# One attention layer: the gathering stage joined to the attention loop, its output added by VectorE

### Which function is being tuned?

```python
top_v, top_i = jax.lax.top_k(gate_scores, 2)
gate_probs = jax.nn.softmax(top_v, axis=-1)
...
out = jnp.einsum('ebsd,bse->bsd', eo, comb)          # two expert rows per token
x = x + jnp.tanh(g_ffn[1]) * out
...
q = (x @ Wq).reshape(B, L, H, hd).transpose(0, 2, 1, 3)     # x: its layer norm
kv = (ctx @ Wkv).reshape(B, Lc, 2, H, hd).transpose(2, 0, 3, 1, 4)
q = _rmsnorm(q, q_gamma)
k = _rmsnorm(k, k_gamma)
attn = jax.nn.softmax(jnp.einsum('bhld,bhmd->bhlm', q, k) * scale, axis=-1)
out = jnp.einsum('bhlm,bhmd->bhld', attn, v)
x = x + jnp.tanh(g_xattn[2]) * (out.transpose(0, 2, 1, 3).reshape(B, L, D) @ Wproj)
```

### Which lines change?

`combine_project` and the attention loop of this layer become one loop, `gathered_attention`, which runs from step -11 to step 34. GpSimd gathers the rows of tile k+11 in step k, between its folds. VectorE adds the rows of tile k+10 in step k. Normalisation and queries of a block of four tiles are spread over the steps. Values of this layer and keys and values of the next are made in the steps before 0. The gated output is taken from PSUM and added to x by one VectorE instruction, in place of ScalarE's copy and GpSimd's addition. Weights are turned through two PSUM banks in place of three.

Besides, `top_two` and `slot_lists` become one stage, `choose_slots`, in which ScalarE takes over one product of each half, the routing shares are computed behind the lists, and this layer's keys and their sums of squares are made by TensorE and ScalarE. The roots of the keys' norms and the clearing of the attention's buffers move to the head of the experts' stage. Roots of the joined loop are taken as exp(-0.5 ln), without a reciprocal. ScalarE's table loads are placed by hand.

```diff
-def combine_project(nc, t, d, layer, later):
+def gathered_attention(nc, t, d, layer, gate_at):
...
+    R, LEAD, ADD = 16, 11, 10
+    TURN, ROWS = (0, 1), 6
+    UNITS = {-11: 3, -10: 3, -9: 3, -8: 3, -7: 3, -6: 4, -5: 3, -4: 3, -3: 2, -2: 2, -1: 1}
...
+        @block.gpsimd
+            for k in range(-LEAD, NT + 2):
+                if 0 <= k < NT:
+                    fold_once(k)
+                    fold_again(k)
+                if 1 <= k <= NT:
+                    heads(k - 1)
+                if k + LEAD < NT:
+                    gather(k + LEAD)
...
+        @block.tensor
+            for k in range(-LEAD, NT + 2):
+                if 1 <= k <= NT:
+                    weigh(k - 1)
+                if k >= 2:
+                    output(k - 2)
+                if 1 <= k <= NT:
+                    turn_share(k - 1)
+                if 0 <= k < NT:
+                    turn(k)
+                for j in units(k):
+                    unit(j)
+                if 0 <= k + 2 < NT:
+                    score(k + 2)
+                if block_at(k, 4) is not None:
+                    turn_query(block_at(k, 4))
+                if block_at(k, 1) is not None:
+                    turn_rows(block_at(k, 1))
+                if block_at(k, 2) is not None:
+                    query(block_at(k, 2))
...
+        @block.scalar
+            for k in range(-LEAD, NT + 2):
+                if 1 <= k <= NT:
+                    widen(k - 1)
+                    keep_heads(k - 1)
+                if block_at(k, 5) is not None:
+                    keep_query(block_at(k, 5))
+                if block_at(k, 1) is not None:
+                    root(block_at(k, 1))
+                if block_at(k, 2) is not None:
+                    keep_rows(block_at(k, 2))
+                if block_at(k, 3) is not None:
+                    square(block_at(k, 3))
+                if 0 <= k < NT:
+                    keep_turned(k)
+                for j in units(k):
+                    keep_unit(j)
+                if 0 <= k + 1 < NT:
+                    exponent(k + 1)
+                if block_at(k, 1) is not None:
+                    centre(block_at(k, 1))
+                if block_at(k, 3) is not None:
+                    root_query(block_at(k, 3))
...
+            def add_rows(n):
+                share = t["share"]
+                v.wait_ge(came[n % R], 32 * (n // R + 1))
+                v.scalar_tensor_tensor(t["x"][:, cols(n)], yg[n % R][:, 0, :], share[:, n:n + 1], t["x"][:, cols(n)], ALU.mult, ALU.add).then_inc(halved, 1)
+                v.wait_ge(halved, n + 1)
+                v.scalar_tensor_tensor(t["x"][:, cols(n)], yg[n % R][:, 1, :], share[:, NT + n:NT + n + 1], t["x"][:, cols(n)], ALU.mult, ALU.add).then_inc(added, 1)
+                v.wait_ge(added, n + 1)
+                v.bn_stats(g_st[:, n % 2, :], t["x"][:, cols(n)]).then_inc(g_stat, 1)
+                v.wait_ge(g_stat, n + 1)
+                v.bn_aggr(g_mv[:, n, :], g_st[:, n % 2, :]).then_inc(g_var, 1)
...
+            def add_out(n):
+                v.wait_ge(out_made, n + 1)
+                v.wait_ge(both_kept, min(n + 2, NT))
+                v.scalar_tensor_tensor(t["x"][:, cols(n)], OUT, t["gate"][:, gate_at:gate_at + 1], t["x"][:, cols(n)], ALU.mult, ALU.add).then_inc(residual, 1)
...
+            for k in range(-LEAD, NT + 3):
+                if 0 <= k + 1 < NT:
+                    raw_weights(k + 1)
+                if 2 <= k < NT + 2:
+                    add_out(k - 2)
+                if block_at(k, 1) is not None:
+                    shift_rows(block_at(k, 1))
+                if block_at(k, 3) is not None:
+                    sum_query(block_at(k, 3))
+                if block_at(k, 4) is not None:
+                    norm_query(block_at(k, 4))
+                if k >= 3:
+                    spread(k - 3)
+                if 0 <= k < NT:
+                    total(k)
+                if k >= 3:
+                    joined(k - 3)
+                if 0 <= k < NT:
+                    invert(k)
+                for j in units(k):
+                    if j < NK:
+                        norm_key(j)
+                if 0 <= k + ADD < NT:
+                    add_rows(k + ADD)
```

```diff
-                select(u)
-                slot_lists(nc, u, stage, E, NG, two_choices)
+                choose_slots(nc, u, d, stage, E, NG, gate_at, behind)
```

More of the change, by code:

```diff
@@ L1326, in _ @@
                 v.tensor_tensor(t["scores"][:, :, 0:E], raw[:], norms[:].unsqueeze(2).broadcast_to([P, NT, E]), ALU.mult)
[L1329 to L1378, removed]
@@ L1569, in gelu @@
             def gelu(b, c):
+                if b == 0 and c == 0:
+                    sc.preload_act_table_set("gelu_and_others")
                 sc.wait_ge(gate_made, C * b + c + 1)
@@ L1951, in slot_lists @@
     NC = 2
+    NK = NT * KEYS // KEY_CHUNK
+    KB = KEY_CHUNK
     with ExitStack() as ctx:
         s = Sems(nc, ctx, stage + "slots")
[L1954 to L1958, removed]
+        steps, sel_ready, sums, iotas, lo_ready, hot_ready, hi_ready, hi_half, listed, taken = (
+            s.one("steps"), s.one("sel_ready"), s.one("sums"), s.one("iotas"), s.two("lo_ready"), s.one("hot_ready"), s.one("hi_ready"),
+            s.one("hi_half"), s.one("listed"), s.one("taken"))
+        table_ready, sized, shifted, exp_ready = s.one("table_ready"), s.one("sized"), s.one("shifted"), s.one("exp_ready")
+        rank_ready, zero_ready, stored = s.one("rank_ready"), s.one("zero_ready"), s.one("stored")
+        k_made, k_squared, k_kept, k_summed = s.one("k_made"), s.one("k_squared"), s.one("k_kept"), s.one("k_summed")
         def sb(name, shape, dt=F32):
             return ctx.enter_context(nc.sbuf_tensor(f"{stage}_slots_{name}", shape, dt))
+        top_rank, work, best = (sb(n, [P, NT, E]) for n in ("top_rank", "work", "best"))
+        one, two = u["hots"]
+        v1, v2, found, p1, p2 = (sb(n, [P, NT]) for n in ("v1", "v2", "found", "p1", "p2"))
+        sc_ = u["scores"][:, :, 0:E]
+        over_e = lambda a: a[:].unsqueeze(2).broadcast_to([P, NT, E])
         rows, zero = u["own_rows"], sb("zero", [P, RW])
@@ L1980, in slot_lists @@
         eid = sb("eid", [P, NB + SINGLES])
+        ksq = [sb(f"ksq{p}", [P, KB]) for p in range(2)]
         ps = u["ps"]
+        kT, wn = u["kT_next"], u["w_next"]
         sel = u["sel"]
@@ L2022, in _, with key @@
-            sc.activation(tile_table[:], tile[:].unsqueeze(2).broadcast_to([P, CH, NHI]), ACT.Copy).then_inc(table_ready, 1)
-            for p in range(2):
+            def key(c):
+                sc.wait_ge(k_made, c + 1)
+                if c >= 2:
+                    sc.wait_ge(k_summed, c - 1)
+                sc.activation(ksq[c % 2][:], ps[:, 5 + c % 2, 0:KB], ACT.Square).then_inc(k_squared, 1)
+                sc.activation(kT[:, c * KB:(c + 1) * KB], ps[:, 5 + c % 2, 0:KB], ACT.Copy).then_inc(k_kept, 1)
@@ new lines, in _ @@
+            sc.activation(lo_table, iota_lo[:].unsqueeze(2).broadcast_to([P, P, CH]), ACT.Copy).then_inc(table_ready, 1)
+            sc.activation(tile_table[:], tile[:].unsqueeze(2).broadcast_to([P, CH, NHI]), ACT.Copy).then_inc(table_ready, 1)
+            for c in range(4):
+                key(c)
+            sc.preload_act_table_set("natural_log_exp_and_others")
+            sc.wait_ge(shifted, 1)
+            sc.activation(p2[:], p2[:], ACT.Exp).then_inc(exp_ready, 1)
+            sc.wait_ge(iotas, 6)
@@ L2038, in product @@
                                     start=(p == 0 and i == 0), stop=(p == 1 and i == CH - 1))
-                ins.then_inc(listed[p], 1)
+                if p == 1:
+                    ins.then_inc(listed, 1)
+            for c in range(4):
+                key(c)
+                if c >= 1:
+                    key_sum(c - 1)
+            counts()
+            key(4)
+            key_sum(3)
+            key(5)
             product(0)
             product(1)
+            key_sum(4)
+            key(6)
+            key_sum(5)
+            key_sum(6)
         @block.vector
@@ L2143, in chosen_experts @@
         m_came, m_tested, m_used = s.two("m_came"), s.two("m_tested"), s.two("m_used")
-        loads = s.one("loads")
+        loads, k_logged, k_rooted, blocks_clear = s.one("loads"), s.one("k_logged"), s.one("k_rooted"), s.one("blocks_clear")
         nonzero = sbs("nonzero", [P, MT * KEYS], 2)
@@ L2194, in _ @@
             sp.dma_start(u["wstat"][:, 0:512], d[f"{behind}_W"]).then_inc(loads, 16)
[L2195 removed]
             for g in range(max(NG - W, 0), NG):
                 store(g)
[L2198 removed]
+            sp.wait_ge(loads, 16)
             for r in range(W):
@@ L2324, in combine_project, with piece, by_group, block_at @@
         cols = lambda n: slice(n * P, (n + 1) * P)
+        def piece(g, c):
+            return slice(GK * g + L * c, GK * g + min(L * c + L, GK))
+        def by_group(a):
+            return a[:].rearrange("p (b h) -> p b h", h=HG)
+        def block_at(k, behind):
```

(126 more changed lines are left out.)

482 lines of the change are left out of this document (270 added, 212 removed).

### Where does the old version spend its time?

One profiled execution on the slowest core, in us unless ns is written; L12 is line 12 of the kernel. 1 busy time (PEld: TensorE's weight loads), 2 busy tenths in 40 slices (PEclk: granted clock), 3 DMA queues, 4 the chain that ended last, 5 costly groups with the idle time before them and its releaser, 6 DMA issues. The chain is left out here.

```text
span 1362.9 us, 26250 instructions
## 1 busy us (share of the span) xinstructions
PE 1071.6 (79%) x8905; PEld 777.0 (57%) x8905; DVE 878.1 (64%) x2038; ACT 776.6 (57%) x1518; POOL 820.4 (60%) x1190
## 2 busy tenths in 40 slices
PE   5682597998528999856599877779997885999992
PEld 4431385666427888545466645547775553666661
DVE  6789967998461211265699969969996687343331
ACT  3378567888544544455588877648887542233220
POOL 5300435888415554387277769738887455688875
PEclk9697798999768999888799979989998896999997
DMA  3000010111037888222011110001110312455542
GB/s 121 9 0 0 1 19 10 20 21 19 1 91 214 249 240 233 74 67 55 2 21 21 20 25 14 1 3 19 21 21 17 147 44 61 89 113 105 114 74 23
DMA packets 98101, 81.63 MB, mean 60 GB/s; under 512 B 54585, under 2 KB 77122, under 8 KB 97714
## 3 DMA queue, kind: packets, MB, share of 16 engines
q1 hardware_dynamic: 82386, 62.19, 16.0%
q0 software_dynamic: 15584, 17.78, 8.0%
HBM read 56.69 MB, written 15.66 MB: 53 GB/s over the span
## 5 line engine op out<-in xcount | busy, mean ns | idle before, releaser
L1743 PE MATMUL ps<-topk_up_sb,topk_wu 128*128 128x512 f32 x256 | 120.7, 608 | 0.4 <-issue 0.4
L1538 POOL DMA_INDIRECT out<-topk_shared,l3f_route_slots x64 | 102.4, 1600 | 20.4 <-issue 14.6
L1627 ACT ACTIVATE topk_ga<-ps 128x512 f32<-128x512 f32 x64 | 38.5, 602 | 124.9 <-PE ps L1743 124.9
L2254 ACT ACTIVATE l1f_g_h<-ps,l1f_g_wd 128x256 f32<-128x256 f32 (+1 forms) x156 | 61.2, 456 | 73.3 <-DMA l1f_g_wd<-l1f_W 37.0
L1893 DVE TENSOR_TENSOR sb_xnT<-topk_ga,ps 128x512 f32<-128x512 f32 x64 | 44.0, 687 | 91.5 <-ACT topk_ga L1627 91.5
L2285 DVE TENSOR_TENSOR l1f_g_y<-ps,l1f_g_wd 128x256 f32<-128x256 f32 (+1 forms) x39 | 15.6, 401 | 133.6 <-PE ps L2227 133.6
L2218 PE MATMUL ps<-l1f_g_xgT,l1f_g_wu 128*128 128x256 f32 (+1 forms) x312 | 71.4, 373 | 8.9 <-ACT l1f_g_xgT L2246 6.5
L2162 POOL DMA_INDIRECT l1f_g_xg<-l1f_rows,l1f_route_slots x71 | 68.3, 962 | 15.5 <-issue 10.4
L1534 POOL DMA_INDIRECT topk_xg<-l3f_rows,l3f_route_slots x64 | 62.6, 979 | 19.7 <-issue 17.7
L554 POOL TENSOR_TENSOR l2x_half<-l2x_prob 128x608 f32<-128x608 f32 x32 | 40.8, 1276 | 53.3 <-ACT l2x_prob L673 53.3
L2227 PE MATMUL ps<-l1f_g_wd,l1f_g_h 128*128 128x128 f32 x568 | 70.6, 277 | 0.0
(11 more groups left out here) (526 smaller groups left out, 3390.8 us busy)
## 6 DMA issues: line engine op xcount, KB each, us to landing
l1f_g_wd<-l1f_W SPq DMA_DIRECT2D x39, 322.0 KB, 4.0
l1f_g_wu<-l1f_W SPq DMA_DIRECT2D x39, 256.0 KB
topk_wu<-l3f_W SPq DMA_DIRECT2D x16, 512.0 KB, 3.8
l1f_y_rows<-l1f_g_y SPq DMA_DIRECT2D x32, 128.0 KB, 4.0
topk_wd<-l3f_W SPq DMA_DIRECT2D x16, 256.0 KB, 2.9
l3f_rows<-l3f_route_own_rows SPq DMA_DIRECT2D x1, 2304.0 KB
sb_x<-x SPq DMA_DIRECT2D x8, 256.0 KB, 6.9
sb_l0f_up<-sb_l0f_up SPq DMA_DIRECT2D x128, 9.6 KB
```

The source lines that it names most:

```text
L1538: pool.indirect_dma_start(out=out_rows, out_offset=spot(g, i), in_=y[g % 2][:, i, :], in_offset=None, compute_op=ALU.add).then_inc(y_added ...
L1743: ins = pe.matmul(ps[:, 2 * (c % 2) + i, :], wu[g % W][:, (i * CX + c) * P:(i * CX + c + 1) * P], xgT[g % 2][:], start=True, stop=True)
L2254: sc.activation(h[g % 2][:, c, 0:rows(g)], ps[:, c, 0:rows(g)], ACT.Gelu, bias=wd[g % W][:, C * P + c:C * P + c + 1]).then_inc(acted, 1)
```

### What were the times without the change?

| what | us |
|---|---|
| median of three runs | 1374.03 |
| the profiled execution, its time | 1364.71 |
| its span in the trace | 1362.9 |
| VectorE busy in the span | 878.1 |
| TensorE busy in the span | 1071.6 |
| GpSimd: 64 gathers of expert rows, busy / idle just before them | 61.0 / 14.8 |
| VectorE, for each block of four tiles: sum of squared queries / scaling of queries / shift | 0.65 / 0.69 / 0.16 |
| VectorE, attention: statistics of one tile, the two instructions | 0.28 and 0.17 |
| GpSimd, attention, for each tile: the three folds / the product of heads / the addition of the output | 1.27, 0.22, 0.85 / 0.47 / 0.48 |

### Faster or slower?

New time over old: 0.9913, so faster.

The kernel after takes 1358.47 us, the median of 8 runs (1354.12 to 1362.87); on the same chip the kernel before takes 1368.66 us (8 runs, 1362.41 to 1375.0). The ratio is 0.9913, 95% interval 0.9892 to 0.9934: about 10 us less, where 28 less were forecast.

A forecast was written before the change was run, and what follows sets the result against it. Gathering was taken as GpSimd-bound, the attention loop and joined stage as VectorE-bound. Savings of 21 us (joined stage), 6 us (choice and lists) and perhaps 1 us (table loads) made 28 us less: 1346 us, 1327 to 1364 8 times in 10.

The forecast's parts named there:

- Two stages of 238 us become one of 217: Gathering stage and attention loop, joined: 38 us to first scores, 128 us and 43 us of steps, 8 us tail; 21 us less.
- a tail of 8: End of the joined stage, behind the ten steps without gathering: 8 us of the 217 us.
- VectorE sets the pace, not GpSimd: Joined-loop step with gathering: VectorE needs about 5.8 us, GpSimd about 5.4, ScalarE and TensorE about 5.
- The output's addition costs VectorE 0.35 us a step: Joined loop: VectorE takes the output from PSUM, about 0.35 us within a step of about 5.8 us.
- Joined choice and lists save 6 us: Choice of experts and lists: 2.8 us between stages, about 2 of shares moved, 1.5 of products given to ScalarE.
- Table loads placed ahead give 1 us: ScalarE's table loads, placed ahead: perhaps 1 us saved.
- The barrier between the stages gone: Between the gathering stage and the attention loop: the barrier disappears, counted within the 21 us less.
- The rival, queues that catch each other in every step: Joined loop: in-order queues catch each other, a step takes 7.4 us, total 1386 us; slower by over 0.5%: 0.07.

### Why the range held, and where the sum went wrong

The forecast was 1346 us (1327 to 1364); measured were 1358.47. The kernel is faster, and the range held it, but the gain is about 10 us and not 28.

**The main cause of the gain** is the joined stage: from the first gather of expert rows to the last statistics it takes 216.2 us in place of 237.6, 21.4 less, since gathering hides behind a loop that VectorE paces. **The main cause of what is missing** is a queue outside that loop: with the counts of chosen experts moved ahead of the key products in TensorE's program, and nothing else changed, the kernel took 1350.93 us, ratio 0.9846 against 0.9913. With GpSimd's drain moved and three table loads put ahead of their waits too, it took 1344.37 us, ratio 0.9805. Of the 20 us between the forecast gain and the 7.8 us by which the two profiled executions differ, 10.7 lie in the choice and the lists, 3.75 right behind the joined stage and 3.25 ahead of the attention of the sub-layer before, where two of the table loads lie.

- **Two stages of 238 us become one of 217: held.** From GpSimd's first instruction at 570.70 to the end of the statistics at 787.82 it is 217.1 us. Its parts missed in both directions. The first scores came after 30.5 us, not 38. The 31 steps from the first row maximum to the last took 173.7 us, where 171 were reckoned for 32: 5.93 us with additions against 5.8, but 4.94 behind them against 4.3. What follows the last row maximum took 12.9 us, where a tail of 8 was reckoned. That the sum came out is luck: 7.5 us too much at the start made up for what was too little behind it.
- **VectorE sets the pace, not GpSimd: held.** With the gathers replaced by plain transfers GpSimd's busy time in 118 us fell from 93.9 to 51.3, and the step stayed at 5.97 us.
- **The output's addition costs VectorE 0.35 us a step: right as a duration, wrong as a price.** With ScalarE's copy and GpSimd's addition put back, VectorE's load fell and the loop took 9.3 us longer: 1367.13 us, ratio 0.9975. From the first gather to the last statistics it was then 223.9 us, so 13.7 of the 21.4 us gained there come without this part of the change. ScalarE's queue got a further instruction that waits for TensorE, and TensorE waits for ScalarE's centred rows in each block; VectorE then waited 12.0 us for scores in four steps. That this chain is how the 9.3 us arise is read from the waits and not shown by a run; another place for the copy in ScalarE's queue wasn't tried.
- **Joined choice and lists save 6 us: failed.** They cost 4.7 us, from the first reduction of scores to the experts' first gather (34.9 before, 39.6 after; 39.7 to 41.0 in the four other runs with this order). The sum took away a barrier and did not follow TensorE's queue, in which the ready counts stand behind key products that wait for ScalarE's tables. VectorE's wait went from 2.79 to 9.31 us. The 2.8 us that the sum took for the cost of the barrier were mostly the counts: without the barrier and with the counts first VectorE still waits 2.14 us. Even then only 2.2 us are gained: 2.4 up to the scan, 1.1 in the lists, and 1.3 given back at their end, where the kernel after has the last sums of the keys still to make on TensorE (410.87 to 412.45).
- **Table loads placed ahead give 1 us: failed in sign.** Three stand behind a wait and not ahead of it, and the sigmoid began 2.3 us later than before. With the loads ahead of their waits, the attention of the sub-layer ahead began 1.8 us earlier, and 1.4 with all three edits together. Between that place and the choice of experts the kernel after lost a further 1.9 us. The seven traces with the same code there lose between -0.1 and 1.95 us, so one trace can't put it down to the change; what it hangs on was left open.
- **"The barrier between the stages gone": a step that was left out.** The barrier went, but the drain that GpSimd makes after gathers moved to the end of the joined stage, where nothing covers it. The gap there grew from 1.11 to 4.86 us. A drain by hand in the loop brought it to 1.34 and cost about 1.5 us in the loop. With plain transfers in place of the gathers it was 1.33.
- **The rival, queues that catch each other in every step (7.4 us a step, 1386 us): fell.** The mean is 5.93 us; from 607 to 725 us VectorE is idle for 11.6 us in all. (Its sum is off too: 22 steps at 7.4 us in place of 5.8 make 35 us more, 1381 us.) The kind of fault was the right one, though. In the loop it comes once in four steps: 8.2 of the 11.6 us are waits ahead of the output's addition, for ScalarE to copy the heads out of the PSUM bank that they share with the output. In the lists it came once and cost 6.9 us.

### What carries over to other kernels?

When work of two stages is put into one in-order queue, follow the queue of each engine, not only the busiest: a ready instruction behind one that waits for another engine waits too, and here the place of one line cost 6.9 us. A barrier taken away leaves its other costs behind, so look for where the drain and the table loads go, and place a load ahead of the wait that should cover it. An engine that sets the pace may still be the right place for a further 0.35 us, if that takes a round trip through two other queues out of the chain.

### What did the runs show of the hardware?

The record of GpSimd's drain at the end of a stage can begin before its last instruction is done, so its cost is read from that instruction's end. In the joined stage with plain transfers in place of the gathers, the drain ended 0.07 us behind it. With gathers by indirect transfers it was 5.3 us, and waiting didn't shorten it: 5.3 us in the kernel before, right behind the last gather, 5.3 us when the drain by hand began 20 us after the last gather had ended, and 5.3 us when it began 56 us after it in the kernel after. Behind the experts' 71 gathers it was 5.9 to 7.5 us. It is paid once, since the drain behind a drain by hand took 0.56 us and ended 0.07 us behind the last instruction.

The sine stage took 104.6 us before and 105.7 after. Four more kernels have it with the code of the kernel after: it took 105.8 us with the counts first, but 108.5 with the drain in the loop, 109.2 with plain transfers (and so other data) and 110.4 with copy and addition put back. In these last three TensorE's granted clock (a share of its full speed) was 0.79, 0.78 and 0.89 in its last 15 us and not 1.00. In those last 15 us TensorE had 44, 40 and 44 products in place of 51, at 11.9, 11.4 and 11.0 us busy in place of 10.7. Why the clock was granted otherwise isn't shown. A few us in a total can come from there, so the total of a single run doesn't settle them, and the stages do.
